# Memory stage of a four-layer transformer kernel: constant rows by transfers, scores kept in PSUM, best-eight weights as a difference of two exponentials, sigmoids by tanh and exponential

## The diff under test

The change does these things, all but the first within `memory_block` and what it reads:

- The constant rows of `rqT` and `rkT`, the edge rows of `qf` and `kf`, and `fill` come by nine transfers on SP's queue from a small constant in HBM (`fillers`); POOL's memsets go. POOL's add of `xn` to `x` is now its first instruction. SP waits for the five edge transfers at the end of the block.
- The variance of `xn` is worked out from the normalisation's own statistics with two small TENSOR_TENSORs, instead of 16 BN_STATS and 16 BN_AGGR.
- Scores stay in PSUM, in four banks in turn (0, 1, 4, 5). ACT's copy to `sc` goes; MAX8, MATCH_REPLACE8 and the exponential read PSUM.
- The weights: ACT also takes the exponential of `sr` (where the marker gives zero) into `rest`, and POOL subtracts, `wt = ex - rest`. DVE's SCALAR_TENSOR_TENSOR goes. The row sum comes from a column of ones behind the 128 values (`av` has 129 columns in a group), so it arrives with the weighed values; DVE then does `coef = 1 / (sum * (1 + exp(-z)))`.
- Sigmoid of `learned` is 0.5 + 0.5 tanh(half), and the gate's sigmoid is written through an exponential, so that no sigmoid is left.
- The order: PE projects chunks 0 and 1, scores tiles 0 and 1, and only then projects chunks 2 and 3; ACT saves chunks 1 to 3, DVE chunk 0. In the loop PE turns tile s-3 and weighs tile s-4; the gates are spread over three passes of DVE.

```diff
         @block.gpsimd
...
         agg_ready, wsum_ready, coef_ready, y_added = sem("agg_ready"), sem("wsum_ready"), sem("coef_ready"), sem("m_y_added")
         block = ctx.enter_context(nc.Block())
...
+            def score(t):
+                if t == 0:
+                    pe.wait_ge(rows_loaded, 16 * 4)
+                    pe.wait_ge(rk_saved, 1)
+                    pe.wait_ge(rq0_saved, 1)
+                if t % TPB == 0 and t:
+                    pe.wait_ge(rq_saved, t // TPB)
+                if t == 2:
+                    pe.wait_ge(h1_saved, 1)
+                if t >= len(SCORE_B):
+                    pe.wait_ge(ex_ready, t - len(SCORE_B) + 1)
+                    pe.wait_ge(replaced, t - len(SCORE_B) + 1)
+                nc.tensor.matmul(m.psum[:, SCORE_B[t % len(SCORE_B)], :], rqT[0:REL_ROW + 1, t * P:(t + 1) * P], rkT[0:REL_ROW + 1, :],
+                                 start=True, stop=True).then_inc(sc_ready, 1)
...
+            route(0)
+            route(1)
+            score(0)
+            score(1)
+            pe.wait_ge(h1_saved, 1)
+            for i in range(TPB):
+                mm = nc.tensor.matmul(m.psum[:, LEARNED_B, i * NC:(i + 1) * NC], h1T[:, i * P:(i + 1) * P], m.uw2_cols[:, :],
+                                      start=True, stop=True)
+            mm.then_inc(learned_ready, 1)
+            pe.wait_ge(logvar_ready, 1)
+            nc.tensor.matmul(m.psum[:, TOTAL_B, 0:1], m.ones[:, :], logvar_sum[:, :], start=True, stop=True).then_inc(total_ready, 1)
+            route(2)
+            route(3)
+            for s in range(2, NT + 4):
...
+                    score(s)
+                if 0 <= s - 3 < NT:
+                    turn(s - 3)
+                if 0 <= s - 4 < NT:
+                    weigh(s - 4)
...
-            sp.wait_ge(zeroed, 2)
-            sp.dma_start(rkT[REL_ROW:REL_ROW + 1, :], a["L0_ffn_reliability_mask"].rearrange("(o n) -> o n", o=1)).then_inc(rel_loaded, 16)
+            zeros, ones = m.fillers[0:1, :], m.fillers[1:2, :]
+            sp.dma_start(rqT[RD:REL_ROW, :], zeros[:, 0:N].broadcast_to([REL_ROW - RD, N])).then_inc(rows_loaded, 16)
+            sp.dma_start(rkT[RD:REL_ROW, :], zeros[:, 0:NKEY].broadcast_to([REL_ROW - RD, NKEY])).then_inc(rows_loaded, 16)
+            sp.dma_start(rqT[REL_ROW:REL_ROW + 1, :], ones[:, 0:N]).then_inc(rows_loaded, 16)
+            sp.dma_start(rkT[REL_ROW:REL_ROW + 1, :], a["L0_ffn_reliability_mask"].rearrange("(o n) -> o n", o=1)).then_inc(rows_loaded, 16)
...
+            for g0 in (0, HALFP):
+                edge = slice(g0 + QROWS, g0 + HALFP)
+                for dst, row in ((m.qf, zeros), (m.kf, ones)):
+                    sp.dma_start(dst[edge, :, :].rearrange("p b n -> p (b n)").bitcast(F32),
+                                 row.broadcast_to([HALFP - QROWS, 2 * N])).then_inc(edges_loaded, 16)
+            sp.dma_start(m.fill[:, :].bitcast(F32), ones[:, 0:BANK].broadcast_to([P, BANK])).then_inc(edges_loaded, 16)
+            sp.wait_ge(edges_loaded, 16 * 5)
...
-            nc.gpsimd.memset(rqT[:, :], 0.0).then_inc(zeroed, 1)
-            nc.gpsimd.memset(rkT[:, :], 0.0).then_inc(zeroed, 1)
-            pool.wait_ge(zeroed, 2)
-            nc.gpsimd.memset(rqT[REL_ROW:REL_ROW + 1, :], 1.0).then_inc(one_row, 1)
-            pool.wait_ge(one_row, 1)
             nc.gpsimd.tensor_tensor(m.x[:, :], m.x[:, :], m.xn[:, :], ALU.add).then_inc(x_added, 1)
-            for i, g0 in enumerate((0, HALFP)):
-                edge = slice(g0 + QROWS, g0 + HALFP)
-                if i:
-                    pool.wait_ge(edge_rows, 2)
-                else:
-                    pool.wait_ge(x_added, 1)
-                nc.gpsimd.memset(m.qf[edge, :, :].bitcast(F32), 0.0).then_inc(edge_rows, 1)
-                pool.wait_ge(edge_rows, 2 * i + 1)
-                nc.gpsimd.memset(m.kf[edge, :, :].bitcast(F32), 1.0).then_inc(edge_rows, 1)
-            pool.wait_ge(edge_rows, 4)
-            nc.gpsimd.memset(m.fill[:, :].bitcast(F32), 1.0).then_inc(filled, 1)
+            for t in range(NT):
+                pool.wait_ge(ex_ready, t + 1)
+                pool.wait_ge(rest_ready, t + 1)
+                if t >= 2:
+                    pool.wait_ge(wT_ready, t - 1)
+                nc.gpsimd.tensor_tensor(wt[:, t % 2, :], ex[:, t % 3, :], rest[:, t % 2, :], ALU.subtract).then_inc(wt_ready, 1)
...
-            for t in range(NT):
-                nc.vector.bn_stats(m.stats[:, t * 6:t * 6 + 6], m.xn[:, t * D:(t + 1) * D]).then_inc(stats_ready, 1)
-            dve.wait_ge(zeroed, 2)
+            nc.vector.tensor_tensor(logvar[:, :], mv[:, :, 1], m.rstd[:, :], ALU.mult).then_inc(var_ready, 1)
+            for i, (src, by) in enumerate(((m.ub2, 0.5), (m.gw, -1.0), (m.gb, -1.0))):
+                nc.vector.tensor_scalar(scaled[:, i:i + 1], src[:, :], by, None, ALU.mult).then_inc(scaled_ready, 1)
+            dve.wait_ge(var_ready, 1)
+            nc.vector.tensor_tensor(logvar[:, :], logvar[:, :], m.rstd[:, :], ALU.mult).then_inc(var_ready, 1)
+            dve.wait_ge(rk_ready, 1)
+            nc.vector.tensor_scalar(rkT[0:RD, :], m.psum[0:RD, RK_B, :], RD ** -0.5, None, ALU.mult).then_inc(rk_saved, 1)
             dve.wait_ge(rq_ready, 1)
-            nc.vector.tensor_scalar(rkT[0:RD, :], m.psum[0:RD, 7, :], RD ** -0.5, None, ALU.mult).then_inc(rq_saved, 1)
-            for c in range(NC):
-                dve.wait_ge(rq_ready, c + 2)
-                nc.vector.tensor_copy(rqT[0:RD, c * BANK:(c + 1) * BANK], m.psum[0:RD, c, :]).then_inc(rq_saved, 1)
-            dve.wait_ge(stats_ready, NT)
-            for t in range(NT):
-                nc.vector.bn_aggr(m.moments[:, t * 2:t * 2 + 2], m.stats[:, t * 6:t * 6 + 6]).then_inc(var_ready, 1)
-            def gates():
+            nc.vector.tensor_copy(rqT[0:RD, 0:BANK], m.psum[0:RD, RQ_B[0], :]).then_inc(rq0_saved, 1)
...
+            for s in range(NT + 5):
                 if s < NT:
-                    dve.wait_ge(sc_saved, s + 1)
-                    nc.vector.max(best[:, s, :], sc[:, s % 4, :]).then_inc(best_ready, 1)
-                t = s - 3
+                    dve.wait_ge(sc_ready, s + 1)
+                    nc.vector.max(best[:, s, :], m.psum[:, SCORE_B[s % len(SCORE_B)], :]).then_inc(best_ready, 1)
+                t = s - 5
                 if 0 <= t < NT:
-                    dve.wait_ge(wt_ready, t + 1)
-                    nc.vector.reciprocal(coef[:, t:t + 1], wsum[:, t:t + 1]).then_inc(wsum_ready, 1)
-                t = s - 1
-                if 0 <= t < NT:
-                    dve.wait_ge(replaced, t + 1)
-                    dve.wait_ge(ex_ready, t + 1)
-                    if t >= 2:
-                        dve.wait_ge(wT_ready, t - 1)
-                    nc.vector.scalar_tensor_tensor(wt[:, t % 2, :], sr[:, t % 2, :], REPLACED, ex[:, t % 2, :], ALU.is_equal,
-                                                   ALU.mult, accum_out=wsum[:, t:t + 1]).then_inc(wt_ready, 1)
+                    if t == 0:
+                        dve.wait_ge(gate_ready, 1)
+                    dve.wait_ge(agg_ready, t + 1)
+                    nc.vector.tensor_scalar(coef[:, t:t + 1], m.psum[:, 6 + t % 2, D:D + 1], gate[:, t:t + 1], None, ALU.mult).then_inc(wsum_ready, 1)
                 if s < NT:
                     dve.wait_ge(best_ready, s + 1)
                     nc.vector.tensor_scalar(nbest[:, s:s + 1], best[:, s, 0:1], -1.0, None, ALU.mult).then_inc(nbest_ready, 1)
-                    if s >= 2:
-                        dve.wait_ge(wt_ready, s - 1)
-                    nc.vector.match_replace(sr[:, s % 2, :], best[:, s, :], sc[:, s % 4, :], REPLACED).then_inc(replaced, 1)
-                t = s - 3
                 if 0 <= t < NT:
-                    if t == 0:
-                        dve.wait_ge(gate_ready, 1)
                     dve.wait_ge(wsum_ready, t + 1)
-                    nc.vector.tensor_scalar(coef[:, t:t + 1], coef[:, t:t + 1], gate[:, t:t + 1], None, ALU.mult).then_inc(coef_ready, 1)
-                t = s - 4
+                    nc.vector.reciprocal(coef[:, t:t + 1], coef[:, t:t + 1]).then_inc(coef_ready, 1)
+                if 0 <= s - 1 < NT:
+                    dve.wait_ge(ex_ready, s)
+                    if s - 1 >= 3:
+                        dve.wait_ge(rest_ready, s - 3)
+                    nc.vector.match_replace(sr[:, (s - 1) % 3, :], best[:, s - 1, :], m.psum[:, SCORE_B[(s - 1) % len(SCORE_B)], :],
+                                            REPLACED).then_inc(replaced, 1)
                 if 0 <= t < NT:
                     dve.wait_ge(coef_ready, t + 1)
-                    dve.wait_ge(agg_ready, t + 1)
                     dve.wait_ge(x_added, 1)
                     xt = m.x[:, t * D:(t + 1) * D]
                     nc.vector.scalar_tensor_tensor(xt, m.psum[:, 6 + t % 2, 0:D], coef[:, t:t + 1], xt,
                                                    ALU.mult, ALU.add).then_inc(y_added, 1)
                 if s == 1:
```

(48 more changed lines are left out.)

145 lines of the change are left out of this document (66 added, 79 removed).

## What the kernel has to compute

```python
query = x @ q_proj_w.T                      # 128 -> 128
rq = query @ router_w.T                     # 128 -> 48
rk = aux_keys @ router_w.T                  # 512 keys -> 48
scores = rq @ rk.T / sqrt(48) + reliability_mask
top_scores, top_idx = top_k(scores, 8)
log_var = log1p(var(x)); normalized_var = log_var / (log_var.mean() + 1e-6)
h1 = gelu(x @ unc_w1.T + unc_b1)
learned = h1 @ unc_w2.T + unc_b2
uncertainty = clip(normalized_var * 0.5 + sigmoid(learned) * 2.5, 0, 5)
gate = sigmoid(gate_w1 * uncertainty + gate_bias)
out = x + gate * (softmax(top_scores) @ aux_values[top_idx])
```

## Where the time went without the edit

| what | us |
|---|---|
| device time, median of 3 executions | 1281.02 |
| lowest and highest | 1280.77 to 1283.27 |
| profiled execution, span from its first to its last instruction | 1280.1 |
| memory stage in the profiled execution, first to last instruction | 377.4 to 441.5 |

### One profiled run, no edit

How to read it: one execution, slowest core, us unless ns; L and a number is a source line. 1 busy time by engine, 2 the same in 40 slices (tenths; PEclk the granted TensorE clock), 3 DMA queues, 4 the chain that set the end, 5 groups by cost and what they waited for, 6 DMA issues and landing times. The chain is left out here.

```text
span 1280.1 us, 26488 instructions
## 1 busy us (share of the span) xinstructions
PE 1226.9 (96%) x10129; PEld 674.3 (53%) x10129; DVE 974.2 (76%) x1668; ACT 876.7 (68%) x2401; POOL 185.8 (15%) x366
## 2 busy tenths in 40 slices
PE   7999999999986879999999999999999999998999
PEld 5777777777864645533333333333333333334677
DVE  6566666666677977999999999999999999936300
ACT  3666566656646520388888888888888888895542
POOL 2333333333345030000000000010000000000100
PEclk9999999999997999999999999999999999998999
DMA  3200000000000031001110001100011000000100
GB/s 83 74 10 10 6 6 10 10 1 4 2 1 1 1 142 39 19 24 51 38 38 25 24 32 39 38 25 22 33 38 38 23 25 32 22 6 1 38 17 17
DMA packets 24891, 34.04 MB, mean 27 GB/s; under 512 B 6685, under 2 KB 18749, under 8 KB 22526
## 3 DMA queue, kind: packets, MB, share of 16 engines
q1 hardware_dynamic: 24766, 32.35, 7.7%
HBM read 24.86 MB, written 5.24 MB: 24 GB/s over the span
## 5 line engine op out<-in xcount | busy, mean ns | idle before, releaser
L1247 DVE TENSOR_REDUCE rowmax<-psum 128x1 f32<-128x1024 f32 x512 | 616.5, 1223 | 32.4 <-PE psum L1100 24.8
L1352 ACT ACTIVATE pb<-psum 128x512 f32<-128x512 f32 x1024 | 554.2, 596 | 74.4 <-PE psum L1145 53.8
L1100 PE MATMUL psum<-kf,qf 64*128 64x512 f32 x1024 | 374.9, 446 | 0.5 <-DVE rowmax L1247 0.4
L1145 PE MATMUL psum<-qf,kf 64*128 64x512 f32 x1024 | 371.8, 444 | 1.1 <-DMA qf<-nT 0.9
L1130 PE MATMUL psum<-pb,vx 128*32 128x256 f32 (+1 forms) x3968 | 323.8, 398 | 3.6 <-issue 3.6
L1145 PEld LDWEIGHTS psum<-qf,kf 64*128 64x128 f32 x1024 | 153.2, 184 | 210.6 <-ACT pb L1352 190.4
L1130 PEld LDWEIGHTS psum<-pb,vx 128*32 128x32 f32 x3968 | 78.5, 107 | 183.5 <-ACT pb L1352 92.5
L548 ACT ACTIVATE pr<-psum,nmax 128x128 f32<-128x128 f32 x256 | 93.8, 366 | 114.5 <-DVE nmax L489 114.4
L1100 PEld LDWEIGHTS psum<-kf,qf 64*128 64x128 f32 x1024 | 152.1, 184 | 14.1 <-DVE rowmax L1247 12.2
L580 POOL TENSOR_TENSOR pr<-pr,rtotal 128x256 f32<-128x256 f32 (+1 forms) x256 | 110.5, 452 | 237.5 <-DVE rtotal L497 237.5
L488 DVE TENSOR_REDUCE nmax<-psum 128x2 f32<-128x256 f32 x128 | 53.7, 420 | 64.8 <-PE psum L349 64.8
(11 more groups left out here) (222 smaller groups left out, 1391.3 us busy)
## 6 DMA issues: line engine op xcount, KB each, us to landing
qf<-q_parts SPq DMA_DIRECT2D x62, 128.0 KB
kf<-k_parts SPq DMA_DIRECT2D x62, 128.0 KB
k_parts<-parts SPq DMA_DIRECT2D x4, 512.0 KB, 3.2
q_parts<-parts SPq DMA_DIRECT2D x4, 512.0 KB, 4.4
x<-in_L_attn_x SPq DMA_DIRECT2D x2, 512.0 KB, 4.7
cos<-cos_table SPq DMA_DIRECT2D x1, 1024.0 KB
sin<-sin_table SPq DMA_DIRECT2D x1, 1024.0 KB
sumsT<-acc SPq DMA_DIRECT2D x60, 16.0 KB
```

The costliest lines, as they stand in the source:

```text
L1100: mm = nc.tensor.matmul(m.psum[:, M_B + (u % 2) * 2 + n % 2, :], qf[ROWS, b, t * P:(t + 1) * P], kf[ROWS, b, c * BANK:(c + 1) * BANK], sta ...
L1145: nc.tensor.matmul(m.psum[:, bank, :], kf[SCORES, b, t * P:(t + 1) * P], qf[SCORES, b, c * BANK:(c + 1) * BANK], start=True, stop=True).th ...
L1247: nc.vector.tensor_reduce(rowmax[:, g % 2, u // 2, u % 2:u % 2 + 1], m.psum[:, M_B + (u % 2) * 2:M_B + (u % 2) * 2 + 2, :].rearrange("p b ...
L1352: nc.scalar.activation(pb[:, s % 3, c, :], m.psum[:, bank_of[(s, c)], :], ACT.Exp, scale=SCALE).then_inc(exp_ready, 1)
```

## Expected

The memory stage was taken as bound by waits up to tile 5's score, then by TensorE at 2.47 us a pass. 11.3 + 1.4 - 1.5 = 11.2 us gained, 1281.0 - 11.2 = 1269.8; range 1266.5 to 1275.

## Timing with the edit

Change in run time: -0.57%.

The changed kernel took 1274.33 us in the median of 10 executions (1271.01 to 1277.21), the kernel before 1281.3 on the same chip. The ratio is 0.9943 with an interval of 0.9926 to 0.9959: 7.3 us less, by the interval 5.3 to 9.5. One execution of the kernel before, 2941.54, is left out of the ratio; without it the median of before is 1281.0. Faster was forecast, and the time lies in the range (1266.5 to 1275); the size forecast was 11.2 us.

A forecast was written before the change was run, and what follows sets the result against it.

The forecast's parts named there:

- First score: Start of the memory stage: VectorE's small TENSOR_TENSOR held by GpSimd's add, score at 383.4, the same as now (383.42).
- rival B: Stage's start: VectorE's first steps are not held by GpSimd's add; 1.5 us more gained, 1268.3; 8 in 100.
- Head: Stage's start to the score of tile 5: that score moves from 406.92 to 395.6, 11.3 us gained.
- rival A: TensorE's clock falls to half before the score of tile 5, over some 8 us; 3.5 lost, 1273.3; 18 in 100.
- Time outside the span: Whole kernel: median taken as 0.9 us above the profiled span of 1280.1, before and after.
- Loop: Score of tile 5 to score of tile 15: ten passes of 2.5 us, 25 against 26.4, 1.4 us gained.
- Tail: Last score to stage's end: 9.7 us against 8.2, 1.5 lost by GpSimd's subtraction after a second exponential.
- C: GpSimd's subtraction and VectorE's work in the passes exclude each other; 13.9 us lost, 1283.7; 8 in 100.
- D: Stage's start: the constant rows land late, beyond 383.4; 2 to 6 us lost, 1272 to 1276; 4 in 100.
- E: Ahead of the first exponential: table loads hold ScalarE twice as long as their rows say; 3.2 us lost, 1273.0; 2 in 100.

The follow-up runs named there:

- hold taken away: Changed kernel with GpSimd's add of xn to x waiting for VectorE's two small TENSOR_TENSORs: 1271.17 us, ratio 0.9925.
- the filler: Changed kernel with seven unread matmuls of ones on TensorE between the projection of chunk 1 and the first score: 1272.23 us, ratio 0.9928.

## Afterwards

### Why the prediction came out as it did

The sign, the range and most of the mechanism were right; the size was 11.2 for 7.3, and nearly all that is missing is the clock in the head.

*First score.* Forecast 6.0 after the stage's start, held by GpSimd's add: 6.14, and 4.50 with the hold taken away. Right, and so is rival B's price (1.5 forecast, 1.64 measured).

*Head.* Forecast 18.2, measured 22.07. The step that failed is the sum at full clock: rival A, given 18 in 100, is what the profiled execution did. Its price was 3.5, for 8 us at half clock; by the windows it was some 13 us, and the filler gave back 4.00. The sum for full clock was no luck: with the gap filled chunk 2, the first turning and the weighing of tile 0 start 9.04, 13.85 and 17.07 after the stage's start (8.9, 13.5 and 17.2 forecast). I had counted the idle 1.9 us ahead of the first score, set against a head with work between, as probably harmless. The reading behind that was loose: ahead of 388 the kernel before has one wait of 1.61 (387.80), not two, and its clock was still at 1.00 till 389.0. The changed kernel's ten executions show the fall as a matter of chance: four have a mean clock of 0.988 and times of 1271.01 to 1271.33, 10 us under the median of before, the profiled one has 0.984 and 1274.1, and the other five 0.979 to 0.983 and up to 1277.21. That it was this stage's clock in each of them isn't shown; only one was profiled.

*Time outside the span.* The sum took it as unchanged and wrote 0.9, a median set against another execution's span. It rose by some 0.6 us. Both versions with the weights on VectorE, and the one with transfers only, have 1.74 to 1.92 like the kernel before; the one with the edge rows by memsets has 2.1. What makes it longer isn't shown.

*Loop.* Forecast 2.5 a pass for a tight hand-over at `wT`: 2.52, with the wait of 0.39 where it was put. That the number came out is partly luck. 2.47 was read as TensorE's floor from a pass without a marked wait, and the floor is 2.20; the wait was to add 0.03 a pass in the mean, and adds 0.32. The two errors cancel. What bound the pass of 2.47 stands in VectorE's timeline of the kernel before:

```profile
410.74 0.34 DVE L776 SCALAR_TENSOR_TENSOR x<-psum,coef,x 128x128 f32<-128x128 f32 x1
...
413.22 0.34 DVE L776 SCALAR_TENSOR_TENSOR x<-psum,coef,x 128x128 f32<-128x128 f32 x1
```

The first ends at 411.08, and the weighing with the marked wait starts 0.15 behind it, at 411.23; the second ends at 413.56, and the weighing without a mark starts 0.14 behind it, at 413.70. Both waited for VectorE, which was busy for 30.0 of 32 us.

*Tail.* Forecast 9.7 for 8.2: 9.67. The way was right too: the last match ends 4.0 behind the last score (4.1 forecast), and the last turning starts right behind GpSimd's last subtraction. But it isn't the subtraction and the second exponential alone that cost. The last turnings of the kernel before, of the changed kernel and of the changed kernel with the weights on VectorE, each behind its last weights:

```profile
438.57 0.60 PE L672 MATMUL psum<-ident,wt 128*128 128x128 f32 x4
```

```profile
426.80 2.53 POOL L748 TENSOR_TENSOR wt<-ex,rest 128x512 f32<-128x512 f32 x2 [1.57 <-ACT rest L862]
...
429.53 0.60 PE L685 MATMUL psum<-ident,wt 128*128 128x128 f32 x4
```

```profile
428.91 0.68 DVE L793 SCALAR_TENSOR_TENSOR wt<-sr,ex 128x512 f32<-128x512 f32 x1
...
429.98 0.60 PE L685 MATMUL psum<-ident,wt 128*128 128x128 f32 x4
```

From the last score the turning starts after 5.27, 6.37 and 6.35 us. So 1.1 of the 1.5 lies ahead of it, with either way of making the weights; in both, the match and the turning stand a pass later than before, which is the likely cause, but no run undid it alone. The other 0.4 lies behind it (3.75 before, 4.16 and 4.15 to the next stage), where the factor `coef` is now worked out after the weighing: 0.46 us from 432.02 to the addition at 432.48.

*Rivals C, D and E.* MAX8 and MATCH_REPLACE8 kept 0.70 and 0.68 from PSUM beside GpSimd's subtraction (C out); the constant rows were there by 4.5 us (D out); an activation follows its load by 1.29 to 1.30 (E out). The Trainium skill (GPSIMD Engine Reference, Key points) says that GpSimd contends with VectorE instructions in a 2-port mode or with two inputs in SBUF. The traces agree for the TENSOR_TENSOR with two such inputs (4.54 beside the add, 0.18 without). Beside a memset one row is an exception: the SCALAR_TENSOR_TENSOR at 391.48 reads `sr` and `ex`, both in SBUF, and kept its 0.69.

*Where the gain is from.* By the stage's profile: 5.8 us from the transfers alone; 1.7 in the head from table loads, statistics and order together, with the clock slow in both; 1.2 in the passes; minus 1.5 in the tail. The 1.7 was not taken apart.

### What to carry to other kernels

A short instruction on one engine can last as long as a long one beside it: when a VectorE row of 16 columns takes microseconds, look on GpSimd for the row that ends with it, and either take that work to the transfers or let the short one go first with one wait. An idle stretch of TensorE on a path can cost more than its length when the clock falls behind it (4.0 us here behind 1.66), so a forecast for a head with waits should be made at both clock levels. A pass without a marked wait is no proof of a floor: see whether its instructions start right behind the end of one on another engine, and take for the floor the sum of the shortest gaps of its parts, wherever they occur in the trace.
